# Two RMS normalizations spelled out as square root, maximum, reciprocal and product in a fused audio tower

**Profiler page.** The page is one execution under the profiler, slowest core; times in us unless marked ns, Lnnn a source line. Parts: engine busy times, 40 slices in busy tenths (PEclk is TensorE's granted clock), DMA queues, the critical chain, the costliest instruction groups (busy, mean ns, idle before and its releaser), DMA issues.

```text
span 417.7 us, 8128 instructions
## 1 busy us (share of the span) xinstructions
PE 385.9 (92%) x2799; PEld 329.6 (79%) x2799; DVE 336.6 (81%) x890; ACT 216.7 (52%) x422; POOL 141.1 (34%) x196
## 2 busy tenths in 40 slices
PE   3899799999999999999999999999999789998990
PEld 2777688888888887888789878988887569977890
DVE  4258639879888988898889888988889995797894
ACT  3446339951786178616862686258634942771000
POOL 4100220114118610851085007510733521115782
PEclk9999899999999999999999999999999969999997
DMA  6374030000000110001000100010000044331135
GB/s 196 87 224 162 2 94 2 2 2 26 20 0 8 22 37 2 8 13 44 0 4 18 44 2 2 19 45 0 2 21 0 7 112 92 96 97 26 33 76 131
DMA packets 21095, 18.54 MB, mean 44 GB/s; under 512 B 5026, under 2 KB 17672, under 8 KB 20750
## 3 DMA queue, kind: packets, MB, share of 16 engines
q1 hardware_dynamic: 17070, 15.23, 13.4%
q0 software_dynamic: 2880, 2.35, 2.5%
q10 hardware_dynamic: 1104, 0.44, 0.5%
HBM read 11.33 MB, written 6.62 MB: 43 GB/s over the span
## 4 chain that ended last, share of the span: by engine, by line
PE 51%; issue 19%; DVE 12%; POOL 9%; ACT 4%; DMA 3%; POOLq 1%; SPq 0%; DVEq 0%; ACTq 0%
PE psB L1059 7%; PE psB L1061 7%; PE psB L1060 7%; PE psC L1087 6%; PE psC L1198 4%; POOL sg L521 3%; POOL h L605 2%; PE psC L1022 2%; PE psC L1024 2%; PE psC L1023 2%; DVE A L1660 2%; DVE qm L1704 2%; PE psA L1022 2%; POOL A L605 1%; DVE A L1663 1%
## 5 line engine op out<-in xcount | busy, mean ns | idle before, releaser
L1059 PE MATMUL psB<-W2h,h1l 128*125 128x512 f32 x192 | 79.2, 412 | 0.1
L1061 PE MATMUL psB<-W2h,h1h 128*125 128x512 f32 x192 | 76.7, 400 | 0.0
L1060 PE MATMUL psB<-W2l,h1h 128*125 128x512 f32 x192 | 76.6, 399 | 0.0
L671 ACT ACTIVATE h2b<-h2b 125x512 f32<-125x512 f32 x48 | 30.2, 630 | 66.0 <-DVE h2b L1615 65.9
L521 POOL TENSOR_TENSOR sg<-euler,sg 125x6 f32<-125x6 f32 x8 | 20.7, 2586 | 100.2 <-DVE sg L1629 100.2
L1061 PEld LDWEIGHTS psB<-W2h,h1h 128*125 128x125 f32 x192 | 36.1, 188 | 9.3
L1615 DVE TENSOR_TENSOR h2b<-psB,b2r 125x512 f32<-125x512 f32 x48 | 33.0, 688 | 12.8 <-PE psB L1061 12.6
L1059 PEld LDWEIGHTS psB<-W2h,h1l 128*125 128x125 f32 x192 | 36.3, 189 | 7.9 <-issue 0.5
L1060 PEld LDWEIGHTS psB<-W2l,h1h 128*125 128x125 f32 x192 | 36.4, 190 | 7.6
L660 ACT ACTIVATE h<-psA,b1c 128x376 f32<-128x376 f32 x64 | 36.3, 579 | 9.6 <-PE psA L1024 8.8
L1606 DVE TENSOR_TENSOR h1l<-h,h1h 128x1504 fp32r<-128x1504 f32 x16 | 27.5, 1719 | 8.1 <-ACT h1h L647 8.1
(11 more groups left out here) (259 smaller groups left out, 931.1 us busy)
## 6 DMA issues: line engine op xcount, KB each, us to landing
xt<-in_x SPq DMA_DIRECT2D x8, 336.0 KB
slot_x<-eb_parts SPq DMA_DIRECT2D x2, 960.0 KB, 9.2
basef<-in_L_tok_W SPq DMA_DIRECT2D x1, 1024.0 KB, 6.5
ewf<-slot_x SPq DMA_DIRECT2D x2, 480.0 KB, 6.1
h2b<-slot_x SPq DMA_DIRECT2D x2, 480.0 KB, 7.4
slot_y<-h SPq DMA_DIRECT2D x4, 240.0 KB, 2.6
slot_y<-A SPq DMA_DIRECT2D x4, 240.0 KB, 3.0
qa<-in_L_attn_w_qkv SPq DMA_DIRECT2D x1, 768.0 KB
```

Of the source, the lines that this page charges most:

```text
L1059: mm(ps, lo, W2h[:, k, :], start=k == 0, stop=False)
L1060: mm(ps, hi, W2l[:, k, :], start=False, stop=False)
L1061: last = mm(ps, hi, W2h[:, k, :], start=False, stop=k == HK - 1)
```

**Timings so far.**

- median of 3 runs: 419.53 us (417.62 to 419.79)
- the profiled execution: 419.53 us, span 417.7 us
- TensorE (matmul) busy: 385.9 us, 92%
- VectorE busy: 336.6 us, 81%
- ScalarE busy: 216.7 us, 52%
- GpSimd busy: 141.1 us, 34%
- mean granted TensorE clock: 0.982

**Reference program.**

```python
# x: (8, 750, 128); per row of the batch:
h = gelu(x @ W1 + b1); h = gelu(h @ W2 + b2)            # 128 -> 512 -> 512
lens = sigmoid((h @ W3 + b3)[..., 0]); lens = lens / lens.sum() * 375
h = warp(x, lens, 375)                                    # 750 tokens -> 375
def rmsnorm(x, w):
    n = sqrt(sum(x * x, axis=2, keepdims=True))
    return x / maximum(n, 1e-12) * w * sqrt(128)
def layernorm(x):                                         # eps = 1e-5
    return (x - mean(x)) / sqrt(var(x) + eps)
def attn(x):
    q, k, v = split(rmsnorm(x, norm_w) @ w_qkv)           # 8 heads of 64, 8 memory keys
    q = softmax(q over channels) * 64 ** -0.5; k = softmax(k over tokens)
    out = (q @ (k^T v)) @ w_out + b_out
    return rmsnorm(out, out_norm_w)
h = h + attn(layernorm(h))
h = h + switch_ffn(layernorm(h))                          # 16 experts, top 1, capacity 225
```

**Patch.** In the first normalization, the layer norm's variance and the RMS norm that follows it were folded into one factor, (128 var)^-0.5. After the change VectorE writes var + eps and 128 var, GpSimd takes (var + eps)^-0.5 and (128 var)^0.5 in one operation of 125 x 6, and VectorE forms the product, its maximum with 1e-12, the reciprocal, and the product with (var + eps)^-0.5, four operations of 125 x 3 in a row. In the second normalization, GpSimd takes the sum of squares to the power 0.5 instead of -0.5, with no maximum ahead of it; the maximum and a reciprocal follow on VectorE; the product with out_norm_w (onr) goes from an operation of its own into three operations of 125 x 128 that also scale, and the residual is added in an operation of its own of 125 x 384. The tile of exponents gets a second half with 0.5.

```diff
@@ -522,24 +524,24 @@
 
             def norm1(b, prev):
 
-                after(pool, c_var, b, 1)
-                if prev is not None:
-                    after(pool, c_xn, prev, 1)
-                pool.tensor_tensor(rs1[:, 1], rs1[:, 0], m_half[:], ALU.pow).then_inc(c_rs1.sem, 1)
+                after(pool, c_var, b, 2)
+                if prev is not None:
+                    after(pool, c_sc, prev, 4)
+                pool.tensor_tensor(rs1[:, 2:4], rs1[:, 0:2], half[:], ALU.pow).then_inc(c_rs1.sem, 1)
 
             def norm2(b, prev):
 
-                after(pool, c_ro, b, 1)
-                if prev is not None:
-                    after(pool, c_h2, prev, 1)
-                pool.tensor_tensor(rs2[:, 1], rs2[:, 0], m_half[:], ALU.pow).then_inc(c_rs2.sem, 1)
+                after(pool, c_ss, b, 3)
+                if prev is not None:
+                    after(pool, c_ro, prev, 1)
+                pool.tensor_tensor(rs2[:, 0], ss[:], p_half, ALU.pow).then_inc(c_rs2.sem, 1)
 
             def norm3(b, prev):
 
                 after(pool, c_var2, b, 1)
                 if prev is not None:
                     after(pool, c_xf, prev, 1)
-                pool.tensor_tensor(rs3[:, 1], rs3[:, 0], m_half[:], ALU.pow).then_inc(c_rs3.sem, 1)
+                pool.tensor_tensor(rs3[:, 1], rs3[:, 0], m_half, ALU.pow).then_inc(c_rs3.sem, 1)
 
             def counts(b, prev):
 
...
@@ -1680,18 +1682,27 @@
                 after(dve, c_mv, b, 1)
                 if prev is not None:
                     after(dve, c_rs1, prev, 1)
-                vec.tensor_scalar(rs1[:, 0], mv1[:, :, 1], float(C), 1e-24 * EPS, ALU.mult, ALU.max).then_inc(c_var.sem, 1)
+                vec.tensor_scalar(rs1[:, 0], mv1[:, :, 1], EPS, None, ALU.add).then_inc(c_var.sem, 1)
+                vec.tensor_scalar(rs1[:, 1], mv1[:, :, 1], float(C), None, ALU.mult).then_inc(c_var.sem, 1)
 
             def normal1(b, prev):
 
                 after(dve, c_rs1, b, 1)
                 if prev is not None:
                     after(dve, c_xn, prev, 1)
+                vec.tensor_tensor(rs1[:, 4], rs1[:, 2], rs1[:, 3], ALU.mult).then_inc(c_sc.sem, 1)
+                after(dve, c_sc, b, 1)
+                vec.tensor_scalar(rs1[:, 5], rs1[:, 4], 1e-12, None, ALU.max).then_inc(c_sc.sem, 1)
+                after(dve, c_sc, b, 2)
+                vec.reciprocal(rs1[:, 6], rs1[:, 5]).then_inc(c_sc.sem, 1)
+                after(dve, c_sc, b, 3)
+                vec.tensor_tensor(rs1[:, 7], rs1[:, 6], rs1[:, 2], ALU.mult).then_inc(c_sc.sem, 1)
+                after(dve, c_sc, b, 4)
                 if prev is not None:
                     after(dve, c_xnt, prev, 1)
                 after(dve, c_mv, b, 1)
                 for j in range(GJ):
-                    last = vec.tensor_scalar(xn[:, j, :], h[:, j, :], mv1[:, j, 0:1], rs1[:, 1, j:j + 1], ALU.subtract, ALU.mult)
+                    last = vec.tensor_scalar(xn[:, j, :], h[:, j, :], mv1[:, j, 0:1], rs1[:, 7, j:j + 1], ALU.subtract, ALU.mult)
                 last.then_inc(c_xn.sem, 1)
 
             def xn_lo(b, prev):
...
@@ -1751,28 +1762,33 @@
 
                 after(dve, c_fin, b, 1)
                 if prev is not None:
-                    after(dve, c_h2, prev, 1)
+                    after(dve, c_on, prev, 3)
                 vec.tensor_tensor(o[:], psC[0][0:TP, 0:GJ * C].rearrange("p (j c) -> p j c", j=GJ),
                                   bor[:].unsqueeze(1).to_broadcast([TP, GJ, C]), ALU.add).then_inc(c_o.sem, 1)
                 after(dve, c_o, b, 1)
+                if prev is not None:
+                    after(dve, c_rs2, prev, 1)
+                    after(dve, c_h2, prev, 1)
                 for j in range(GJ):
                     vec.tensor_tensor_reduce(osq[:, j, :], o[:, j, :], o[:, j, :], 1.0, 0.0, ALU.mult, ALU.add,
                                              ss[:, j:j + 1]).then_inc(c_ss.sem, 1)
+
+            def residual(b, prev):
                 after(dve, c_ss, b, 3)
-                if prev is not None:
-                    after(dve, c_rs2, prev, 1)
-                vec.tensor_scalar(rs2[:, 0], ss[:], 1e-24, None, ALU.max).then_inc(c_ro.sem, 1)
-                vec.tensor_tensor(o[:], o[:], onr[:].unsqueeze(1).to_broadcast([TP, GJ, C]), ALU.mult).then_inc(c_on.sem, 1)
-
-            def residual(b, prev):
-                after(dve, c_on, b, 1)
                 after(dve, c_rs2, b, 1)
+                if prev is not None:
+                    after(dve, c_on, prev, 3)
+                vec.tensor_scalar(rs2[:, 1], rs2[:, 0], 1e-12, None, ALU.max).then_inc(c_ro.sem, 1)
+                after(dve, c_ro, b, 1)
+                vec.reciprocal(rs2[:, 2], rs2[:, 1]).then_inc(c_ro.sem, 1)
+                after(dve, c_ro, b, 2)
+                for j in range(GJ):
+                    vec.scalar_tensor_tensor(osq[:, j, :], o[:, j, :], rs2[:, 2, j:j + 1], onr[:], ALU.mult, ALU.mult).then_inc(c_on.sem, 1)
+                after(dve, c_on, b, 3)
                 after(dve, c_hres, b, 1)
                 if prev is not None:
                     after(dve, c_base, prev, 3)
-                for j in range(GJ):
-                    last = vec.scalar_tensor_tensor(h2[:, j, :], o[:, j, :], rs2[:, 1, j:j + 1], hres[:, j, :], ALU.mult, ALU.add)
-                last.then_inc(c_h2.sem, 1)
+                vec.tensor_tensor(h2[:], hres[:], osq[:], ALU.add).then_inc(c_h2.sem, 1)
 
             def moments2(b, prev):
                 after(dve, c_h2, b, 1)
```

More of the change, by code:

```diff
@@ L104, in audio_tower @@
         neg_g = sb("neg_g", [TP, G])
-        m_half = sb("m_half", [TP, GJ])
+        half = sb("half", [TP, 2, GJ])
+        m_half, p_half = half[:, 0], half[:, 1]
         euler = sb("euler", [TP, TJ])
@@ L160, in audio_tower @@
         mv1 = sb("mv1", [TP, GJ, 2])
-        rs1 = sb("rs1", [TP, 2, GJ])
+        rs1 = sb("rs1", [TP, 8, GJ])
         xn = sb("xn", [TP, GJ, C])
@@ L181, in audio_tower @@
         ss = sb("ss", [TP, GJ])
-        rs2 = sb("rs2", [TP, 2, GJ])
+        rs2 = sb("rs2", [TP, 3, GJ])
         h2 = sb("h2", [TP, GJ, C])
@@ L257, in audio_tower @@
         c_h = counted("c_h", 1); c_hres = counted("c_hres", 1); c_bn = counted("c_bn", 3); c_mv = counted("c_mv", 1)
-        c_var = counted("c_var", 1); c_rs1 = counted("c_rs1", 1)
+        c_var = counted("c_var", 2); c_rs1 = counted("c_rs1", 1); c_sc = counted("c_sc", 4)
         c_xn = counted("c_xn", 1); c_xnt = counted("c_xnt", 1); c_xh = counted("c_xh", 1); c_xl = counted("c_xl", 1)
@@ L267, in audio_tower @@
         c_m = counted("c_m", 1); c_rk = counted("c_rk", 1); c_ms = counted("c_ms", 1)
-        c_fin = counted("c_fin", 1); c_o = counted("c_o", 1); c_ss = counted("c_ss", 3); c_rs2 = counted("c_rs2", 1); c_ro = counted("c_ro", 1)
-        c_on = counted("c_on", 1); c_h2 = counted("c_h2", 1)
+        c_fin = counted("c_fin", 1); c_o = counted("c_o", 1); c_ss = counted("c_ss", 3); c_rs2 = counted("c_rs2", 1); c_ro = counted("c_ro", 2)
+        c_on = counted("c_on", 3); c_h2 = counted("c_h2", 1)
         c_bn2 = counted("c_bn2", 3); c_mv2 = counted("c_mv2", 1); c_var2 = counted("c_var2", 1); c_rs3 = counted("c_rs3", 1); c_xf = counted("c_xf", 1)
@@ L497, in _ @@
                       allow_small_or_imprecise_dtypes=True).then_inc(s_const, 1)
-            pool.memset(m_half[:], -0.5).then_inc(s_const, 1)
+            pool.memset(p_half, 0.5).then_inc(s_const, 1)
+            pool.memset(m_half, -0.5).then_inc(s_const, 1)
             pool.memset(euler[:], float(np.e)).then_inc(s_const, 1)
@@ L1760, in out_norm @@
                                              ss[:, j:j + 1]).then_inc(c_ss.sem, 1)
+            def residual(b, prev):
                 after(dve, c_ss, b, 3)
+                after(dve, c_rs2, b, 1)
                 if prev is not None:
-                    after(dve, c_rs2, prev, 1)
-                vec.tensor_scalar(rs2[:, 0], ss[:], 1e-24, None, ALU.max).then_inc(c_ro.sem, 1)
-                vec.tensor_tensor(o[:], o[:], onr[:].unsqueeze(1).to_broadcast([TP, GJ, C]), ALU.mult).then_inc(c_on.sem, 1)
-            def residual(b, prev):
-                after(dve, c_on, b, 1)
-                after(dve, c_rs2, b, 1)
+                    after(dve, c_on, prev, 3)
[6 more added lines that the diff above has]
+                after(dve, c_on, b, 3)
                 after(dve, c_hres, b, 1)
@@ L2199, in _ @@
             pipeline(opening, step, ending)
-N_CONST = 15
+N_CONST = 16
 N_WR = 13
```

**Predicted.** The prediction took TensorE to set the pace, with VectorE's xl having 0.8 us of slack before it. It summed 419.5 + 3.6 (rows) + 0.7 (tail) = 423.8 us, range 420.3 to 428.0 us.

**Outcome.** New time over old: 1.0092, so slower.

The changed kernel takes 423.01 us (median of 6 runs, 421.86 to 424.15), the kernel before 418.98 us in the same comparison (417.62 to 419.79): 4.0 us more, ratio 1.0092 with a 95% interval of 1.0068 to 1.0115. The forecast was 423.8 us in a range of 420.3 to 428.0 us.

A forecast was written before the change was run, and what follows sets the result against it.

The forecast's parts named there:

- The first step of the forecast: Whole kernel: TensorE, busy 92% of the span, sets the pace; its weight load leaves xl 0.8 us of slack.
- The prices of VectorE's own operations: VectorE ahead of xl: 0.55 us leave, about 0.85, 0.4 and 0.6 us come in; net 1.3 us.
- GpSimd's power on six elements instead of three: First normalization: 0.90 us becomes 1.8 to 2.8 us, ending 0.1 to 1.1 us after VectorE is ready.
- The residual would lose its slowdown beside dx: VectorE's residual: 1.72 us beside GpSimd's dx, 0.87 us without it; may give up to 0.8 us back.
- the strongest way to the other side: Residual loses its slowdown, six-element power takes 1.8 us or less, xl stays within slack, only the tail pays: 420.2 us.
- A loss of 0.6 us per row over six rows: TensorE's rows: xl later than its 0.8 us of slack loses 0.6 us per row, 3.6 us over six.
- The estimate of xl's delay: VectorE's stretch up to xl: xl comes 0.6 to 2.4 us later against 0.8 us of slack.
- A further 0.7 us in the tail: Tail: the longer residual delays VectorE's variance, and so GpSimd's last power ahead of the remaining gathers, by about 0.7 us.

**Why the prediction was right, and which of its steps missed.**

The main cause of the measured 4.0 us (423.01 against 418.98 us) is a wait of TensorE for xl, the low part of the normalized tokens xn, which VectorE writes late. In the middle of the pipeline TensorE's weight load waits 0.92 us for xl, where before it had 0.8 us of slack, and the step takes 43.13 instead of 42.39 us; over the five steps that have this wait it makes 3.57 us. The remaining 0.4 us were not located.

xl is 1.6 us later in its step. The change's own operations make 1.15 us of it. The rest, 0.5 us, comes from dx, GpSimd's 640-wide subtraction of neighbouring tokens: it had cost the residual on VectorE (three 128-wide operations that add the attention's result to its input) 0.8 us, and now costs xn 1.3 us (from its start to that of the next operation 2.20 us, before 0.88). Both are needed. With the wide part of dx left out, so that only its 128-wide part can still hold VectorE, the changed kernel took 418.15 us, and the kernel before, with the same part left out, 418.26 us. With the first normalization put back the changed kernel took 418.39 us. With dx put later instead, which freed xn as well, the complete changed kernel took 423.04 us, but there TensorE waited 0.8 to 1.1 us per row for tokens that dx let in late.

Point by point:

- The first step of the forecast, that TensorE sets the pace and that what counts is the 0.8 us of slack between xl and the weights that wait for it, was right. Operations like the change's, 1.4 us of them, put where VectorE waits 1.1 us for the queries, left the time at 418.28 us; the amount of VectorE work is not what costs.
- The prices of VectorE's own operations, a net 1.3 us: right. Each is measured from start to start. The four small ones take 0.83 us from the last read of the squares' sums to xn, where the maximum and the product with onr took 0.67 us before; the maximum and the reciprocal of the residual take 0.40 us, the addition 0.59 us. That makes 0.83 - 0.67 + 0.40 + 0.59 = 1.15 us.
- GpSimd's power on six elements instead of three would take 1.8 to 2.8 us and be waited for: wrong. It took 1.37 us, ended 0.34 us before VectorE was ready, and cost nothing. Doubling 0.90 us overstates it, since three more elements add only 0.47 us; and the 2.8 us that a six-element power takes elsewhere in the kernel contain a wait for VectorE (last section).
- The residual would lose its slowdown beside dx and give up to 0.8 us back: half right. The residual did go from 1.72 to 0.88 us. But the slowdown moved to xn: dx starts 0.47 us earlier (226.98 against 227.45 us), since the power ahead of it starts and ends earlier, and xn starts 0.13 us later (226.82 against 226.69 us), so the two now meet. It costs xn 1.4 us by the durations (2.27 against 0.85) where the residual had lost 0.84. The forecast left xn out here: a term of at most 0.8 us less was in truth 0.5 us more.
- As the strongest way to the other side the forecast named 420.2 us, if the residual lost its slowdown and the power took 1.8 us or less. Both conditions came true and the time did not follow, for the same reason.
- A loss of 0.6 us per row over six rows, 3.6 us: it was 0.71 us per step over five steps, 3.57 us, so the forecast had a smaller loss in more rows, and the same sum. The estimate of xl's delay, 0.6 to 2.4 us, held the 1.6 us, though two of its terms were off in opposite directions: too long a power, too cheap a meeting with dx.
- A further 0.7 us in the tail: wrong. From the last row's squares (384.03 us before, 385.10 after) to the end of the power that the remaining gathers stand behind, it took 5.57 us before (389.60) and 5.42 us after (390.52). The residual is 1.0 us longer there, but 0.67 us leave ahead of it with the maximum and the product, and the power starts 0.25 us behind the start of the variance operation instead of 0.75 us, since that operation took 0.66 us before, beside a gather issued by GpSimd, and takes 0.17 us after.

So the time was hit within 0.8 us (4.3 us more were forecast, 4.0 measured). The bottleneck and the slack were read rightly; the power, the meeting with dx, the number of rows and the tail were mispriced, and that they made up for each other was luck.

On the meeting itself: an xn operation that took 0.34 us takes up to 1.60 us in the trace, about the 1.61 us of dx, and the three return to 0.86 us when dx is moved away; an operation that reads PSUM and one SBUF tile beside dx (0.69 us before) is not slowed. The Trainium skill, "SBUF — State Buffer", section "Who interferes with whom", says that VectorE and GpSimd share a port pair as an exclusive lock, that whichever starts first keeps it for its whole instruction while the other blocks, and that a VectorE instruction with at most one SBUF input outside the two-port modes does not contend. For dx this case's traces agree: VectorE's operations wait it out whole and are not slowed in proportion. xn reads only one tile from SBUF besides its per-partition factors and waits all the same, so by that rule it would have to run in a two-port mode; no trace here shows the mode. As far as GpSimd's spans can be read, the traces do not agree for the small powers on GpSimd: with the first normalization alone changed, two products of 125 x 3 with both inputs in SBUF took 0.15 and 0.16 us while GpSimd's power of 125 x 3 ran (227.05 to 228.14 us), as long as they take alone.

**What to carry to other kernels.**

Before adding work to an engine that is not the bottleneck, find the operation that the bottleneck waits for next and measure the slack up to it. Here added work was free up to that slack and paid nearly in full beyond it (1.6 us of delay against 0.8 us of slack cost 0.7 us per step), and the same work elsewhere was free altogether. Then ask which operations of VectorE and GpSimd will overlap once their starts have moved: here a shift of half a microsecond moved the wait for a GpSimd operation from one VectorE operation to another, and made it 1.3 us instead of 0.8. Moving the long GpSimd operation out of the way can help only if nothing, such as the reuse of its input tile by a load, waits for it in turn.

**What the runs showed of the hardware that had not been expected.**

GpSimd waits for VectorE as well, and a duration in a profile can contain such a wait. The power on six elements for the sigmoid, before (timeline):

```profile
251.14 1.75 DVE L1730 SCALAR_TENSOR_TENSOR qa<-qa,rq 125x1536 f32<-125x1536 f32 x1
...
251.31 2.77 POOL L521 TENSOR_TENSOR sg<-euler,sg 125x6 f32<-125x6 f32 x1 [9.79 <-DVE sg L1629]
```

VectorE's operation, which reads two inputs from SBUF, ends at 252.89 us, and the power about 1.2 us after that. After the change, the powers in the tile view (duration ns min/median/max):

```profile
L530 POOL TENSOR_TENSOR rs<-rs,half x8: 1322/1367/1367, 55.1 to 352.2; 125x6 f32<-125x6 f32 x8
...
L537 POOL TENSOR_TENSOR rs<-ss,half x8: 852/857/890, 96.9 to 385.2; 125x3 f32<-125x3 f32 x8
...
L523 POOL TENSOR_TENSOR sg<-euler,sg x8: 1367/2772/2774, 40.8 to 338.5; 125x6 f32<-125x6 f32 x8
```

Six elements per partition take 1.37 us when nothing holds them, three take 0.86 us; the minimum of the sigmoid's power, 1.37 us, is the same figure, and its median of 2.77 us is the held one. The power of the second normalization went from 1.19 to 0.86 us, and no longer runs beside the product with onr, which left; with the first normalization alone changed that product stays, and the power beside it takes 1.09 us:

```profile
226.88 0.55 DVE L1776 TENSOR_TENSOR o<-o,onr 125x384 f32<-125x384 f32 x1
227.05 1.09 POOL L537 TENSOR_TENSOR rs<-rs,half 125x3 f32<-125x3 f32 x1 [0.71 <-DVE rs L1775]
227.35 0.15 DVE L1693 TENSOR_TENSOR rs<-rs 125x3 f32<-125x3 f32 x1
```

A minimum of half the median, in a group of one shape, was the sign in the profile before that the median was no price for new work.
